# Six plain output blocks instead of eight, denser mixing units, and stores issued by GpSimd in the block products

### What is the reference?

```python
def fake_quant(x, scale, zp):
    q = jnp.clip(jnp.round(x / scale + zp), 0.0, 255.0)
    return (q - zp) * scale

x = x + jnp.matmul(fake_quant(_layernorm(x), x1_scale, x1_zp),        # x: (2, 1024, 2048)
                   fake_quant(ctx_4096, x2_scale, x2_zp))             # ctx: (2, 2048, 2048)
t = _layernorm(x)
dots = jax.nn.softmax(t @ centroids.T / 0.1, axis=-1)                 # 64 clusters
hits = dots > 0.01
dense = t @ weight.T + bias                                           # weight: (2048, 2048)
out = jnp.where(jnp.any(hits, axis=1)[:, None] & jnp.any(hits, axis=0)[assignments][None, :], dense, 0)
x = x + out
```

### What was edited?

OP goes from 8 to 6, so the last two plain blocks are 4 and 5, and NW from 8 to 10 windows. The 16 mixing units are put on tile 3, tiles 4 to 6, and every tile from 8 to 19, four to a block. Raw weights of the first pair are loaded after the last unit's store. In the windows GpSimd issues the stores and the y loads (on semaphores of their own), and SyncE issues block loads and raw weights only, in another order, the first block a window earlier.

```diff
-        OP = 8
+        OP = 6
...
-        UNIT_AT = {n: u for u, n in enumerate([3] + [GA * o + g for o in range(1, OP - 2) for g in range(GA - 1)])}
+        N0 = GA * (OP - 2)
+        UNIT_AT = {n: u for u, n in enumerate([3] + list(range(GA, GA + 3)) + list(range(2 * GA, N0 + 4)))}
...
+        F0 = first_tile(0)
+
+        def stored_at(n):
+
+            return (stored[n % 2], 16 * (n // 2 + 1)) if n < F0 else (stored_w[n % 2], 16 * ((n - F0) // 2 + 1))
+
+        def y_in_at(n):
+            return (y_in[n % 2], 16 * (n // 2 + 1)) if n < F0 + 2 else (y_in_w[n % 2], 16 * ((n - F0) // 2))
+
+        def load_y(eng, n):
+
+            if n < NTILES:
+                b, o, c = PIECES[n]
+                if n >= 2:
+                    eng.wait_ge(*stored_at(n - 2))
+                eng.dma_start(out_sb[n % 2], y_d[b, o, :, c * G:(c + 1) * G]).then_inc(y_in_at(n)[0], 16)
+
+        def store_tile(eng, n):
+
+            b, o, c = PIECES[n]
+            wait(eng, final_step, n + 1)
+            at = b * MB + c * G
+            eng.dma_start(out_t[o, :, at:at + G], out_sb[n % 2]).then_inc(stored_at(n)[0], 16)
...
-            for blk in range(4):
-                load_raw(0, blk)
-            n0 = GA * (OP - 2)
-            for n in range(n0, n0 + 4):
+            for n in range(N0, N0 + 4):
                 store(n)
+                if n in UNIT_AT:
+                    store_unit(UNIT_AT[n])
+                if n == max(UNIT_AT):
+                    for blk in range(4):
+                        load_raw(0, blk)
...
             for w in range(NW):
-                m = first_tile(w)
-                for i in range(4):
-                    load_block(w, i)
-                store(m)
-                load_block(w, 4)
-                load_raw(w + 2, 0)
-                load_raw(w + 2, 1)
-                load_block(w, 5)
-                store(m + 1)
-                load_block(w, 6)
-                load_raw(w + 2, 2)
-                store(m + 2)
-                load_raw(w + 2, 3)
-                store(m + 3)
...
+                if w == NW // 2 - 2:
+                    load_block(0)
+                for step in (1, 2, 3, "raw 0", "raw 1", "raw 2", 4, "raw 3", 5, 6):
+                    if not isinstance(step, int):
+                        load_raw(w + 2, int(step[-1]))
+                    elif w == NW // 2 - 1:
+                        wait(sp, product_ready, products_of(w, step - 1))
+                        load_block(step)
...
-            for w in range(NW):
-                pool.wait_ge(pmax_ready, w + 1)
-                pool.partition_all_reduce(pair_w[w % 2][:, 1:2], pair_w[w % 2][:, 0:1], P,
-                                          bass.bass_isa.ReduceOp.max).then_inc(pall_ready, 1)
+            for w in range(NW + 1):
+                if w < NW:
+                    pool.wait_ge(pmax_ready, w + 1)
+                    pool.partition_all_reduce(pair_w[w % 2][:, 1:2], pair_w[w % 2][:, 0:1], P,
+                                              bass.bass_isa.ReduceOp.max).then_inc(pall_ready, 1)
+                if w > 0:
+                    for n in range(first_tile(w - 1), first_tile(w)):
+                        store_tile(pool, n)
+                        load_y(pool, n + 2)
...
-                        mask_tile(o, g)
+                        mask_and_unit(o, g)
...
-            for n in range(n0, n0 + 4):
-                finish(n)
+            for n in range(N0, N0 + 4):
+                finish_and_mix(*TILES[n])
```

More of the change, by code:

```diff
@@ L260, in bass_xattn_ffn @@
         waited = sem("waited")
+        stored_w, y_in_w = [[sem(f"{k}{n}") for n in range(2)] for k in ("stored_w", "y_in_w")]
         peak_ready, peaks_out, peak_step = [sem(n) for n in "peak_ready peaks_out peak_step".split()]
@@ L419, in load_w @@
                 sp.dma_start(w_f[s], w_t[o]).then_inc(w_in[s], 16)
[L421 to L426, removed]
-            def store(n):
[L429 to L433, removed]
+            def store(n):
+                store_tile(sp, n)
+                load_y(sp, n + 2)
             def store_unit(u):
@@ L465, in part_of_block, with load_block @@
                 return t_rows[:, HALF * a:HALF * (a + 1), r, l, c, :]
[L467 to L472, removed]
+            def load_block(i):
                 for a in range(2):
@@ L485, in _ @@
             for n in range(2):
-                load_y(n)
+                load_y(sp, n)
             for o in range(OP - 2):
@@ L493, in _ @@
                         store_unit(UNIT_AT[n])
-            for blk in range(4):
-                load_raw(0, blk)
-            n0 = GA * (OP - 2)
-            for n in range(n0, n0 + 4):
+            for n in range(N0, N0 + 4):
                 store(n)
+                if n in UNIT_AT:
[3 more added lines that the diff above has]
+                        load_raw(0, blk)
             wait(sp, xn_saved, 16 * 4)
-            wait(sp, dense_ready, n0 + 4)
+            wait(sp, dense_ready, N0 + 4)
             for q in range(4):
                 sp.dma_start(XYh[:, 4 * q:4 * q + 4, 0:2 * MB], t_d[1, 4 * q:4 * q + 4].rearrange("n p m -> p n m")).then_inc(t_in, 16)
-            store(n0 + 4)
-            store(n0 + 5)
+            store(N0 + 4)
+            store(N0 + 5)
             load_raw(1, 0)
             load_raw(1, 1)
-            store(n0 + 6)
+            store(N0 + 6)
             load_raw(1, 2)
             load_raw(1, 3)
-            store(n0 + 7)
+            store(N0 + 7)
             for w in range(NW):
-                m = first_tile(w)
-                for i in range(4):
-                    load_block(w, i)
-                store(m)
-                load_block(w, 4)
-                load_raw(w + 2, 0)
-                load_raw(w + 2, 1)
-                load_block(w, 5)
-                store(m + 1)
-                load_block(w, 6)
-                load_raw(w + 2, 2)
-                store(m + 2)
-                load_raw(w + 2, 3)
-                store(m + 3)
-            for s in range(2):
-                wait(sp, stored[s], 16 * NTILES // 2)
+                if w == NW // 2 - 2:
[6 more added lines that the diff above has]
+                        load_block(step)
+            for n in range(F0 - 2, F0):
+                sp.wait_ge(*stored_at(n))
+            for n in range(NTILES - 2, NTILES):
+                sp.wait_ge(*stored_at(n))
         @block.gpsimd
@@ L1340, in finish @@
                 dve.tensor_tensor(t, t, q_bc[:, at:at + G], ALU.mult).then_inc(select_step, 1)
-                dve.wait_ge(y_in[n % 2], 16 * (n // 2 + 1))
+                dve.wait_ge(*y_in_at(n))
                 dve.wait_ge(select_step, n + 1)
@@ L1461, in _ @@
                 out_scale(o, o % 2)
-            n0 = GA * (OP - 2)
-            for n in range(n0, n0 + 4):
-                finish(n)
+            for n in range(N0, N0 + 4):
+                finish_and_mix(*TILES[n])
             pair_max(0)
-            finish(n0 + 4)
+            finish(N0 + 4)
             pair_scale(0)
             mix_weights(0)
-            finish(n0 + 5)
+            finish(N0 + 5)
             for i in (0, 1, 2):
                 part_low(0, i)
-            finish(n0 + 6)
+            finish(N0 + 6)
             for i in (3, 4):
                 part_low(0, i)
-            finish(n0 + 7)
+            finish(N0 + 7)
             for i in (5, 6):
@@ L1769, in product @@
                 if before < 0:
-                    pe.wait_ge(masked_ready, n0 + NP * w + i + 1)
+                    pe.wait_ge(masked_ready, N0 + NP * w + i + 1)
                 elif before % NP == 0:
```

### What does the profiler show before the change?

One profiled execution on the slowest core, in us unless ns is written; L12 is line 12 of the kernel. 1 busy time (PEld: TensorE's weight loads), 2 busy tenths in 40 slices (PEclk: granted clock), 3 DMA queues, 4 the chain that ended last, 5 costly groups with the idle time before them and its releaser, 6 DMA issues.

```text
span 977.3 us, 12914 instructions
## 1 busy us (share of the span) xinstructions
PE 902.2 (92%) x4746; PEld 423.8 (43%) x4746; DVE 742.8 (76%) x1099; ACT 392.9 (40%) x403; POOL 143.9 (15%) x95
## 2 busy tenths in 40 slices
PE   0589999999999999999999997999999999579997
PEld 0234444444455456444444443444444444234443
DVE  7988665996899999789898895456796781378673
ACT  2556656998935444223323322022431330042140
POOL 0014322683235810000000000000000000000000
PEclk9999999999999999999999999999999999889999
DMA  7897988898989100254553436473422497542321
GB/s 296 307 323 279 323 284 289 307 325 281 301 280 350 60 1 1 98 194 151 194 192 142 183 140 205 171 287 113 162 89 95 164 343 261 179 137 102 107 86 65
DMA packets 76986, 192.19 MB, mean 197 GB/s; under 512 B 8192, under 2 KB 22528, under 8 KB 75904
## 3 DMA queue, kind: packets, MB, share of 16 engines
q1 hardware_dynamic: 76928, 191.41, 56.0%
HBM read 132.66 MB, written 58.72 MB: 196 GB/s over the span
## 4 chain that ended last, share of the span: by engine, by line
PE 56%; DVE 26%; DMA 8%; ACT 4%; issue 4%; SPq 1%; DVEq 0%; ACTq 0%
PE ps L1539 18%; PE ps L1782 8%; PE ps L1784 8%; PE ps L1783 8%; DVE RX L1371 4%; PE ps L1685 3%; PE ps L1686 3%; PE ps L1687 3%; DMA out_t<-RQ 3%; DMA RC<-in_ctx_t 2%; DVE RX L1374 2%; DVE XY L1010 2%; DVE RX L1359 2%; DVE wst L1203 2%; DVE RQ L1343 1%
## 5 line engine op out<-in xcount | busy, mean ns | idle before, releaser
L1685 PE MATMUL ps<-XY,R 128*128 128x512 f16 x512 | 195.6, 382 | 7.8 <-DVE R L1210 6.0
L1686 PE MATMUL ps<-XY,R 128*128 128x512 f16 x512 | 195.5, 382 | 0.0
L1687 PE MATMUL ps<-XY,R 128*128 128x512 f16 x512 | 195.3, 382 | 0.0
L1782 PE MATMUL ps<-XY,R 128*128 128x512 f16 x448 | 170.6, 381 | 16.9 <-DVE R L1447 16.6
L1783 PE MATMUL ps<-XY,R 128*128 128x512 f16 x448 | 170.6, 381 | 0.0
L1784 PE MATMUL ps<-XY,R 128*128 128x512 f16 x448 | 170.6, 381 | 0.0
L1539 PE MATMUL ps<-R,RQ 128*128 128x512 f16 x512 | 111.6, 379 | 4.4 <-DVE XY L988 4.4
L888 ACT ACTIVATE acc<-acc,rsel,bnst 128x512 f32<-128x512 f32 x32 | 26.0, 814 | 187.1 <-DVE acc L1486 187.1
L1685 PEld LDWEIGHTS ps<-XY,R 128*128 128x128 f16 x512 | 50.5, 99 | 67.7 <-DVE R L1210 6.9
L1539 PEld LDWEIGHTS ps<-R,RQ 128*128 128x128 f16 x512 | 49.7, 98 | 66.2 <-issue 4.0
L1687 PEld LDWEIGHTS ps<-XY,R 128*128 128x128 f16 x512 | 50.4, 98 | 61.3 <-issue 1.7
(11 more groups left out here) (188 smaller groups left out, 1304.6 us busy)
## 6 DMA issues: line engine op xcount, KB each, us to landing
RC<-in_ctx_t SPq DMA_DIRECT2D x64, 512.0 KB, 5.4
XY<-in_x SPq DMA_DIRECT2D x16, 1024.0 KB, 7.8
XY<-in_xT SPq DMA_DIRECT2D x32, 512.0 KB, 7.3
y_kept<-XY SPq DMA_DIRECT2D x32, 512.0 KB, 6.7
RQ<-y_kept SPq DMA_DIRECT2D x64, 256.0 KB, 2.6
out_t<-RQ SPq DMA_DIRECT2D x64, 256.0 KB, 3.6
mixed_rows<-RX SPq DMA_DIRECT2D x16, 1024.0 KB, 4.0
RX<-in_w_t SPq DMA_DIRECT2D x32, 512.0 KB, 5.5
```

The source lines that it names most:

```text
L1685: pe.matmul(acc, w_hi[s][:, k, :], hi, start=(k == 0), stop=False)
L1686: pe.matmul(acc, w_hi[s][:, k, :], lo, start=False, stop=False)
L1687: return pe.matmul(acc, w_lo[s][:, k, :], hi, start=False, stop=(k == NK - 1))
L1782: pe.matmul(acc, p_hi[i][:, k, :], hi, start=(k == 0), stop=False)
```

### How fast was the old version?

| what | value |
|---|---|
| time, median of three runs | 982.07 us |
| the profiled execution's own time | 979.1 us |
| its span | 977.3 us |
| TensorE busy | 902.2 us (92%) |
| VectorE busy | 742.8 us (76%) |
| ScalarE busy | 392.9 us (40%) |
| GpSimd busy | 143.9 us (15%) |
| mean granted TensorE clock | 0.981 |
| plain matmuls (L1685, L1686, L1687) | 3 x 512 records, 195.6 + 195.5 + 195.3 us busy |
| product matmuls (L1782, L1783, L1784) | 3 x 448 records, 170.6 us busy each |
| bytes moved by DMA | 192.19 MB |

### Did it help?

The kernel needs nearly the same time, 0.46% more.

The changed kernel takes 985.29 us (median of 11 runs, 982.68 to 988.22), the kernel before 980.38 us in the same rounds: a ratio of 1.0046, 95% interval 1.0028 to 1.0064, so slower by 4.9 us. The profiled execution took 988.22 us, the slowest of the eleven, with a span of 986.4 us; the spans of the others are 980.9 to 984.9. The profiled execution of the kernel before took 979.1 us, 1.3 us under its median. Sums made in the new trace stand therefore about 3 us above the median, and differences between the two traces some 4 us above the difference of the medians.

A forecast was written before the change was run, and what follows sets the result against it. VectorE was taken to bound the plain stretch, TensorE the products: 540.8, tiles 62.2, windows 362.5 and tail 5.9 give 971.4; adding 2, 2.7, 2 and 2 gives 980.1 against 977.3, 2.9 more: 985 us, range 977 to 993.

The forecast's parts named there:

- VectorE sets the plain stretch, not the matmuls: Plain stretch: VectorE, one weight block behind TensorE, sets the pace; weights of block 5 ready at about 540.8 instead of 526.05.
- the 2 us for units that wait for ScalarE: Mixing units: 2 us added to the sum because some units wait for ScalarE, as some do now.
- the wait for weights is the price: Before block 5: TensorE wants its weights near 517 and stands some 23 us until about 540.8.
- the first bound: Plain stretch: block 5's weights, ready at about 540.8 behind VectorE's units, then six tiles (62.2 us) before the products.
- The lowered clock: After TensorE's standstill for block 5's weights: 2 us added for a lowered clock.
- The stall saved: Middle of the products: the 16.6 us stall goes, and about 2 us of slow matmuls behind it.
- Late weights of the second pair: Products: 2.7 us added because these weights come late behind the 8 MB reload of mixed rows and the y loads.
- 2 of small gaps: Products: 2 us added for small gaps that the products show now.
- a tail of 5.9 us: End of the kernel, after the ten windows of products: 5.9 us, taken over from the trace before the change.

### Why was the prediction right?

**The outcome and its main cause.** The prediction said 985 us, slower by 2.9 us; measured were 985.29, slower by 4.9 us. The change has two parts: six plain blocks with denser mixing units, and new queues in the block products (GpSimd issues the stores and y loads, SyncE the loads in another order). The queues alone, on the kernel with eight plain blocks, gave 963.91 us, 17.0 under the kernel before. With them in place, going from eight plain blocks to six costs 985.29 - 963.91 = 21.4 us, although it takes 48 matmuls, 10.4 us, away. The cause is VectorE's mixing work ahead of the products: 16 units of about 7.35 us each must end before the raw weights of the first pair of blocks can even be loaded, and they now have to end before a plain stretch that is 82.9 us shorter. With eight of the units made tiny (8 to 16 columns an operation in place of 512 to 1024), and nothing else, the products started at 579.5 instead of 606.2 us and the kernel took 964.75 us: 20.5 of the 21.4 us came back.

**VectorE sets the plain stretch, not the matmuls: right.** Two more units were to stand before the weights of the last plain block, ready at 540.8 instead of 526.05, or 542.8 with the 2 us for units that wait for ScalarE. Measured: 542.2. TensorE's wait for them was put at 23 us and is 19.7. It begins at 522.6 instead of near 517: TensorE had stood 9.2 us for the weights of the block before and then run slowly, which the prediction left out. That cancels, since VectorE sets when the wait ends.

**That the wait for weights is the price: right in the number, wrong as a cause.** The sum ran from the ready weights over six tiles and a slow clock to a start of the products at 605, 607 with the 2 us for ScalarE; it was 606.2. But with the weights prepared two tiles earlier the wait only moved: products started at 603.6 and the kernel took 984.85 us. A second chain ends at the same place: the last unit at 578.3, its store (4.0 us), the raw weights (at VectorE at 592.15), the peak over them (4.4 us), four mixes and the first low half, begun at 604.9. That the first bound, taken for the only one, gave the right start is luck. The second chain has a part that the prediction didn't price and no run shortened: in all five kernels with six plain blocks the products start 27.9 to 29.7 us after the last unit ends, and VectorE stands 13.8 to 15.7 us of that for the last unit's store and the raw weights, which the kernel loads only after that store. Whether loading them earlier, into a place of their own, would help wasn't run.

**The lowered clock: right in kind.** After the long stand the profile grants 0.75 from 540 to 550 us, with 30 matmuls in 7.75 busy microseconds, and 1.00 from 550 on. Full is the upper of the clock's two levels, 2.4 GHz, 0.50 the lower, 1.2 GHz; TensorE had stood for 19.7 us before it ran at the lower one. After both waits the first matmul is 0.61 us long instead of 0.38. The Trainium skill, TensorE: Matmul & The Clock Gate, Part 1, says that the array is throttled unless activity releases it; the trace agrees, with 0.50 while TensorE stood from 530 to 540. From 542.2 to 606.2 us are 64.0 us, where six tiles at full clock are 62.2, so 1.8 was paid where 2 was forecast; 1.4 of it lies in the first seven matmuls.

**The stall saved: right, a little too small.** Forecast were 16.6 us and 2 of clock. The products of the eight-block kernel shrank from 309.0 to 289.9 us, by 19.1, to what their matmuls take. The reason given, loads of weights, y and stores standing behind block loads in SyncE's queue, holds in the main. With only the stores and y loads moved to GpSimd the kernel took 969.17 us, and with the new order of loads too 963.91. In the kernel before, a store took 7.5 us (median) to land from 800 to 860 us, and a y load could only be issued behind it. The DMA engines were busy 66% of that time; with the queues changed they were busy 69% in the same 60 us, without a stall, and a store landed in 2.9 us. So it isn't less traffic that helped. The Trainium skill, DMA: Bandwidth & Descriptors, in Queues, rings and completion order, says that each DMA engine takes turns between queues at packet granularity. The stores' shorter time on a queue of their own agrees with that, but no run here shows the turns themselves, and y loads became slower, 4.7 us against 2.6.

**Late weights of the second pair: right, a little too small.** 2.7 us and 2 of small gaps were forecast. The trace has a wait of 3.3 us for the second window's first part, 1.6 us for the reloaded rows, and a stretch of 368.9 us instead of 362.5, 6.4 too long. The reason given holds too: SyncE issues a store at 597.99 us, behind the 8 MB reload, can issue the next y load only at 613.67, and the second pair's raw weights go out at 617.77 and 625.64. In the kernel with tiny units the stretch was 369.9, 7.4 over its matmuls. With a start of the products 1.6 us later than the matmuls alone would give, and a tail of 7.5 us where the eight-block kernel with the new queues has 6.6, that is 9.9 of the 10.4 us that fewer matmuls had saved, and so that kernel didn't beat the eight-block one (963.91 us).

**The step that failed: a tail of 5.9 us "as in the trace now".** From the last product to the end it is 10.6 us. After VectorE's last operation 7.5 us pass instead of 2.8, because GpSimd issues the last transfers. With the last window's four stores and two y loads given back to SyncE the kernel took 980.74 us, level with the kernel before (ratio 1.0003, 0.9986 to 1.0019). So a term of 4.7 us was missing, almost as large as the whole measured loss.

**How near the number came by luck.** The sum stands at 980.1 us, 2.8 over the old span (the prediction wrote 2.9); the new trace's span is 986.4. Of the 6.3 us between them 4.7 are the tail and 2.4 the products, and the start of the products came 0.8 earlier than forecast. That trace is the slowest execution of its kernel, 2.9 us over the median, so the medians differ by only 4.9 where the traces differ by 9.1. With the 4.7 us in it the prediction would have said about 7.6 us slower, 2.7 too much; which other term was smaller in the median executions isn't known. And the 985 itself was 2.9 added to 982.07, where the kernel before took 980.38 in the common rounds: a base 1.7 us too high and a difference 2.0 us too small.

### What carries over to other kernels?

Before moving work from a full engine to a sparser algorithm, ask which engine prepares the new form, and whether it has the time: here 10.4 us of matmuls were taken away, and the kernel took 21.4 us longer, since VectorE's preparation had to end in a plain stretch 82.9 us shorter. When a wait names a late input, look for a second chain that ends at the same place before pricing the wait; moving the input earlier moved the wait and changed the time by 0.4 us. Waits for stores don't belong in the queue that feeds a critical engine: moving them out gave 11.8 us. The very last stores are a case of their own: here they were better left with SyncE, by 4.6 us.

### What did the runs show of the hardware?

- A program whose last transfers GpSimd issues ended later here: the last store was issued at 979.19 us and took about 2.6 us to land, and the span ended at 986.4, some 4.6 us after that with nothing else recorded. With the last window's stores on SyncE the span ended 2.8 us after VectorE. The kernels run here with GpSimd's stores to the end have tails of 7.5 us with six plain blocks and 6.5 to 6.6 with eight, those without 2.8 to 2.9. Whether the time lies in the confirmation of the transfer or in GpSimd's own end is open.
- Issuing one store or y load occupied GpSimd for 0.54 to 0.56 us; SyncE's shortest took 0.32 to 0.34. The profile counts GpSimd's transfers as software_dynamic, 6240 packets, beside hardware_dynamic for SyncE's. The Trainium skill, DMA: Bandwidth & Descriptors, section SWDGE vs HWDGE vs iDMA, says that GpSimd's cores compute the descriptors in software; the queue's name agrees.
- No slowing of VectorE was seen beside GpSimd's transfers: the same reduction took 4.42 us in both kernels, and with the queues alone changed the eight windows ran at their matmuls' pace, 289.9 us for 290.
